# A gated cross-attention and expert block on eight cores: w2 loaded inside the scan, its squares by block products, sends regrouped, a shorter chain to the gates

## The chip, the cores and the metric

The kernel runs on the 8 cores of one Trainium2 chip. Each core has 4 of the 32 batches (tokens x and context, 128 x 256 each) and all weights. The metric is the device time of the slowest core in microseconds; lower is better.

## The reference, cut to what matters

```python
def align_one(small, large):            # context 128x256, layernorm(x) 128x256
    D = pairwise_euclidean(small, large)
    R = dtw_cost(D)                     # R[i,j] = D[i,j] + min(R[i-1,j], R[i,j-1], R[i-1,j-1])
    i, j, valid = backtrack(R)          # from the last cell, least of diagonal, up, left
    return zeros.at[j].add(small[i] * valid)
def ffn(X):                             # 8 experts, top 2, and one shared expert
    shared = silu(X @ sW1 + sb1) @ sW2 + sb2
    act = sqrt(softplus(X @ routing_W.T + expert_bias))
    combine = top2(act)                 # the two largest, others zero
    y_e = silu(X @ rW1[e] + rb1[e]) @ rW2[e] + rb2[e]
    return shared + sum_e combine[:, e] * y_e
x = x + tanh(g_xattn) * align(ctx, layernorm(x))
x = x + tanh(g_ffn) * ffn(layernorm(x))
```

## The kernel before

One program per core, with a hand-written stream for each engine and semaphores between them; nothing reorders the code, so the order within an engine is that of its text. The stages:

**Set-up.** SP loads the tokens `xt` and contexts `ct`, then w1 (L326, L328) and w2 (L329, L330; 1.15 MB). PE turns contexts and tokens and forms the squared distances; ACT takes roots (L526) in three groups of batches, (0), (1, 2) and (3), into `Dst`. Eight transfers from SBUF to SBUF, four batches by two sides of 35 KB, carry `Dst` to `Dall`, where each of 128 lanes holds a strip of the table. They are issued by `send` (L312 to L315), which first waits for its group of roots:

```python
eng.wait_ge(dst_r, QB * (1 + ROOTS.index(next(pair for pair in ROOTS if b in pair))))
lane = QUAD * b + SIDE * side
eng.dma_start(Dall[lane:lane + QB, 1:W + 1, :], Dst[:, b, side, :]).then_inc(done, 16)
```

SP sends batches 0 and 1, POOL (2, 0), (2, 1), (3, 0), ACT (3, 1). After its spread tables DVE squares w1 in two halves (L1278) and ACT squares w2 in two halves (L537); both feed `wpart`, whose columns PE totals (L969, L970) for the scales of the 16-bit halves that the weights are split into.

**Scan.** 70 steps (L1314), each on DVE: a minimum (L1321), a scan along the strip (L1327), a shuffle to the next lane (L1330). Every second step also works on a second table (L1283, L1288, L1297), for which ACT makes `run_add` (L609). Step 0 waits for all eight sends. Beside it, in ACT's loop over m (one round for two steps), the weights' halves are made, and PE makes the tables for the walk, `tables(g)` for g from 0 to 15 (L955, L956, eight matmuls each), with weight transfers through PSUM (`take_high`, L946) and `fill` between them.

**Walk.** After the best cell (L1359 to L1365) DVE follows the path in 63 steps, L1383. PE then turns it into `pHigh` and `pLow` (L1035 to L1040), DVE makes masks, PE the aligned sums.

**Gates.** DVE takes mean and variance (L1402, L1406), POOL adds the epsilon (L485) and takes the power -1/2 (L487). DVE makes the logits (L1427 to L1434) and their magnitude `mag` (L1438), ACT exp and log, DVE softplus and the top two (L1457 to L1472), POOL their roots (L490), and DVE the gates (L1474 to L1480). The gates go to PE in three bfloat16 parts, each a rounding and a residue:

```python
nc.vector.tensor_copy(cfb[:, :, 2:5, :], gate[:, :, :].unsqueeze(2).to_broadcast([P, B, 3, E])).then_inc(rt, 1)
link(nc.vector.tensor_tensor(res[:, :, :], gate[:, :, :], cfb[:, :, 2, :], ALU.subtract))
nc.vector.tensor_copy(cfb[:, :, 1:6:4, :], res[:, :, :].unsqueeze(2).to_broadcast([P, B, 2, E])).then_inc(rt, 1)
```

(L1484 to L1490, with one more pair.) PE turns them (L1136) and spreads one gate row per expert (L1120, `gate_rows`). POOL's L405 takes the low halves of the hidden values of each expert in the same stretch.

**Experts and output.** `hidden`, `silu`, `high_halves`, `gated` and `second` (L1107, 12 matmuls an expert) run over nine experts, slot 0 being the shared one. `second(0)` is dealt out around the turning of the gates. DVE adds the residual (L1512, two batches at once), SP stores two batches at once (L344).

## Time and profile before

| | us |
|---|---|
| median of 3 runs (132.27 to 132.59) | 132.36 |
| profiled execution | 132.03 |
| its span, slowest cores 5 and 6 | 130.2 |
| spans of cores 0 to 7 | 129.0, 128.9, 129.9, 129.1, 129.0, 130.2, 130.2, 128.2 |
| PE busy | 99.6 (76%) |
| DVE busy | 104.3 (80%) |
| ACT busy | 92.0 (71%) |
| POOL busy | 62.3 (48%) |
| first step of the scan, cores 0 to 7 | 23.3, 23.8, 23.9, 24.2, 24.2, 24.4, 24.5, 23.8 |

The profile's times are those of one execution and of its slowest core, counted from the first instruction. The 1.8 us between span and execution lie outside all instructions. Busy time is no cause by itself; what counts is who is waited for in each stage. "PEclk" is the clock that TensorE was granted, 1.00 being 2.4 GHz and 0.50 being 1.2 GHz.

### The profile page before, as it was taken

To read this page: it belongs to the slowest core of one execution; us is meant where nothing else is said; L and a number is where in the kernel's file an instruction comes from. 1 tells how busy PE (TensorE), PEld (TensorE's weight loads), DVE (VectorE), ACT (ScalarE), POOL (GpSimd) and SP (SyncE) were. 2 spreads that over 40 slices of the span, in tenths; PEclk is the share of its full clock that TensorE was granted. 3 is DMA by queue.
4 is the path that set the end of the run, shared out by engine and by line. 5 is a ranking of instruction groups with operands and counts; after the bars stand their busy time and mean duration, and the time that the engine had idled before them with its cause. 6 is when DMAs were issued, how large, how long until landed. Compare 5 with 4: busy or idle time off the path is not lost.

```text
span 130.2 us, 2879 instructions; the slowest of 8 cores (128.2 to 130.2 us)
## 1 busy us (share of the span) xinstructions
PE 99.6 (76%) x781; PEld 72.2 (55%) x781; DVE 104.3 (80%) x736; ACT 92.0 (71%) x231; POOL 62.3 (48%) x107
## 2 busy tenths in 40 slices
PE   3999620079985265489939999997898998999980
PEld 3899620077434152446717564354587996686760
DVE  6587596499969999999998999999958599886231
ACT  3455777096379998876787999996776584977400
POOL 7459089012860000000003999999994252585620
PEclk9999985555599955558997799999999999999999
DMA  3889943000000000000000000000000000000004
GB/s 101 194 229 232 293 65 36 4 3 0 3 0 0 0 3 0 0 8 0 0 3 5 0 3 0 0 0 9 2 5 0 0 5 0 0 5 0 0 0 161
DMA packets 6349, 4.45 MB, mean 34 GB/s; under 512 B 1232, under 2 KB 6310, under 8 KB 6334
## 3 DMA queue, kind: packets, MB, share of 16 engines
q1 hardware_dynamic: 5808, 3.97, 11.7%
q10 hardware_dynamic: 334, 0.19, 0.8%
q0 software_dynamic: 192, 0.11, 0.7%
q8 instruction: 6, 0.10, 0.3%
q14 instruction: 9, 0.07, 0.2%
HBM read 3.43 MB, written 0.52 MB: 30 GB/s over the span
## 4 chain that ended last, share of the span: by engine, by line
DVE 49%; PE 32%; DMA 5%; issue 4%; POOL 4%; ACT 3%; DVEq 0%; POOLq 0%
DVE junk L1383 16%; PE bank L1107 9%; DMA Dall<-Dst 5%; PE bank L825 5%; DVE RL L1297 4%; DVE arena L1330 4%; PE bank L932 4%; DVE arena L1321 4%; DVE arena L1327 3%; PE bank L924 3%; DVE run_min L1305 3%; DVE run_min L1283 3%; DVE LF L1288 2%; PE bank L864 2%; ACT Dst L526 2%
## 5 line engine op out<-in xcount | busy, mean ns | idle before, releaser
L1383 DVE SCALAR_TENSOR_TENSOR junk<-bank,VZ,table 128x128 f32<-128x128 f32 x63 | 22.1, 350 | 2.4
L405 POOL TENSOR_TENSOR b2rest<-b,b2part 9x256 f32<-9x256 f32 x1 | 0.7, 657 | 32.1 <-ACT b2part L676 32.1
L1327 DVE TENSOR_TENSOR_SCAN arena<-arena,Dall 128x33 f32<-128x33 f32 x70 | 14.9, 213 | 0.0
L405 POOL TENSOR_TENSOR Dall<-xnT,Dall 128x512 f16<-128x512 f32 x9 | 10.4, 1156 | 8.1 <-ACT Dall L802 6.7
L1321 DVE TENSOR_TENSOR arena<-arena 128x32 f32<-128x32 f32 x70 | 11.9, 170 | 2.9 <-DMA Dall<-Dst 2.8
L609 ACT ACTIVATE run_add<-LF 128x64 f16<-128x64 f16 x35 | 9.1, 261 | 7.1 <-DVE LF L1288 6.9
L1107 PE MATMUL bank<-w,Dall 128*128 128x256 f16 x108 | 13.0, 273 | 0.1
L955 PE MATMUL bank<-RL,spreadM 128*128 128x128 f16 x64 | 10.7, 247 | 2.2 <-DVE RL L1297 2.1
L405 POOL TENSOR_TENSOR made<-xn,made 128x384 f16<-128x384 f32 x13 | 11.7, 909 | 0.1
L1107 PEld LDWEIGHTS bank<-w,Dall 128*128 128x128 f16 x108 | 10.0, 98 | 2.6 <-issue 1.2
L566 ACT CAST made<-bank 128x384 f16<-128x384 f32 x24 | 11.4, 474 | 0.0
L1297 DVE TENSOR_TENSOR_SCAN RL<-run_add,run_min 128x66 f16<-128x66 f16 x35 | 9.8, 279 | 1.2 <-ACT run_add L609 1.1
L956 PE MATMUL bank<-RL,spreadM 128*128 128x128 f16 x64 | 10.7, 248 | 0.0
L618 ACT ACTIVATE table<-bank 128x512 f16<-128x512 f32 (+1 forms) x17 | 9.7, 576 | 1.3 <-PE bank L956 1.3
L825 PE MATMUL bank<-ident,ones 128*128 128x128 f32 x38 | 8.6, 360 | 2.2 <-POOL ones L360 2.2
L1330 DVE STREAM_SHUFFLE arena<-arena 128x1 f32<-128x1 f32 x68 | 9.8, 144 | 0.0
L898 PE MATMUL bank<-w,xTs 128*128 128x384 f16 x24 | 9.3, 387 | 0.3 <-ACT w L571 0.3
L924 PE MATMUL bank<-ident,sq 128*128 128x128 f32 x16 | 3.8, 431 | 7.4 <-ACT sq L545 7.4
L899 PE MATMUL bank<-w,xTs 128*128 128x384 f16 x24 | 9.1, 377 | 0.0
L900 PE MATMUL bank<-w,xTs 128*128 128x384 f16 x24 | 9.0, 376 | 0.0
L955 PEld LDWEIGHTS bank<-RL,spreadM 128*128 128x128 f16 x64 | 6.9, 109 | 3.7 <-DVE RL L1297 3.4
L825 PEld LDWEIGHTS bank<-ident,ones 128*128 128x128 f32 x38 | 7.4, 262 | 2.8 <-POOL ones L360 2.2
(305 smaller groups left out, 331.7 us busy)
## 6 DMA issues: line engine op xcount, KB each, us to landing
w1f<-L_ffn_rW SPq DMA_DIRECT2D x2, 512.0 KB, 7.7
w2f<-L_ffn_rW SPq DMA_DIRECT2D x1, 1024.0 KB
xt<-x SPq DMA_DIRECT2D x4, 128.0 KB, 3.9
out<-sq SPq DMA_DIRECT2D x2, 256.0 KB, 2.3
ct<-ctx SPq DMA_DIRECT2D x3, 128.0 KB, 4.8
Dall<-Dst SPq DMA_DIRECT2D x4, 35.0 KB
...
```

The lines of the kernel that those rows point to most:

```text
L405: return nc.gpsimd.tensor_tensor(o, whole, high, ALU.subtract)
L566: nc.scalar.copy(item_half(n, 0), item_bank(n)).then_inc(high_r, 1)
L618: nc.scalar.activation(table[:, rows, :].rearrange("p i (q w) -> p q i w", q=QB), pTab[g % 3].rearrange("p q (i w) -> p q i w", i=GROUP)[: ...
L825: nc.tensor.matmul(o, ones[:, :], ident[:, :], start=True, stop=True)
L955: nc.tensor.matmul(pTab[g % 3][:, q, :], spreadM[:, 0, q, :], RL[:, rows, 0:W], start=True, stop=False)
L956: mm = nc.tensor.matmul(pTab[g % 3][:, q, :], spreadM[:, 1, q, :], RL[:, rows, 1:W + 1], start=False, stop=True)
L1107: mm = nc.tensor.matmul(pY[k], halves[:, s % 3, a, S * k:S * k + S], w2[:, b, (s - 1) % NE, :], start=(s == 0 and k % 2 == 0 and (a, b) == ...
L1297: nc.vector.tensor_tensor_scan(RL[:, rows, :].rearrange("p t w -> p (t w)"), run_add[:, rows, :].rearrange("p t w -> p (t w)"), run_min[:, ...
L1321: nc.vector.tensor_tensor(M[:, t, 1:W + 1], R[:, t, 1:W + 1], R[:, t, 0:W], ALU.min).then_inc(mrow, 1)
L1327: nc.vector.tensor_tensor_scan(R[:, t + 1, :], M[:, t, :], Dall[:, :, t], BIG, ALU.min, ALU.add).then_inc(costs, 1)
L1330: nc.vector.stream_shuffle(M[:, t + 1, 0:1], R[:, t, W:W + 1], shift[1]).then_inc(mrow, 1)
L1383: nc.vector.scalar_tensor_tensor(out=junk[:, :], in0=far_iota, scalar=VH[:, i + 1:i + 2], in1=table[:, i, :], op0=ALU.is_le, op1=ALU.mult, ...
```

## The change

1. w2's two loads go out from SP behind its sends, once step 0 of the scan has run, on a semaphore of their own.
2. The sends: POOL takes (0, 0), (0, 1), (1, 0), SP (1, 1), (2, 0), (2, 1), ACT (3, 0), (3, 1).
3. w1's squares go from DVE to ACT, ahead of a table load. w2's squares on ACT are gone: PE adds up the 18 products of w2's 128x128 blocks with themselves in one PSUM tile, three after each of tables 3 to 8; DVE multiplies by the identity with accumulation ahead of step 52 (`trace`), PE totals over the partitions after tables 11, ACT copies the total in round 31, POOL makes w2's scale from it, behind its other scales.
4. Gates: masks wait for `pHigh` alone; DVE adds the epsilon; the logits are scaled by `back` first and by `rstd2` batch by batch; the second of the top two is no longer freed of the first by a subtraction, a maximum takes the place of the sum; the three roundings and residues become four operations of two tensors. Two clock-raising matmul groups are dropped, and `second(0)` for batches 2 and 3 comes behind the turning of the gates.
5. End: the last expert takes the batches in the order 0, 2, 1, 3 and waits from the third on for an output, which is made and stored batch by batch, by SP and ACT in turn.

```diff
@@ send and stores
+        LAST_ORDER = (0, 2, 1, 3)
+        def store(eng, n):
+            k = LAST_ORDER[n]
+            eng.wait_ge(o_r, n + 1)
...
@@ sync
-            sync.dma_start(w2f[:, E, :], sW2).then_inc(w_in, 16)
-            sync.dma_start(w2f[:, 0:E, :], rW2.rearrange("e h d -> h e d")).then_inc(w_in, 16)
...
-            for b in range(B // 2):
-                for side in range(2):
-                    send(sync, b, side, dall[0])
+            for b, side in ((1, 1), (2, 0), (2, 1)):
+                send(sync, b, side, dall[0])
+
+            sync.wait_ge(costs, 1)
+            sync.dma_start(w2f[:, E, :], sW2).then_inc(w2_in, 16)
+            sync.dma_start(w2f[:, 0:E, :], rW2.rearrange("e h d -> h e d")).then_inc(w2_in, 16)
...
-            for k in range(0, B, 2):
-                sync.wait_ge(o_r, k // 2 + 1)
-                sync.dma_start(o_v[:, k:k + 2, :], ot[:, k:k + 2, :]).then_inc(o_out, 16)
-            sync.wait_ge(o_out, 16 * (B // 2))
+            for n in (0, 2):
+                store(sync, n)
+            sync.wait_ge(o_out, 16 * B)
...
@@ gpsimd
-            for b, side in ((2, 0), (2, 1), (3, 0)):
+            for b, side in ((0, 0), (0, 1), (1, 0)):
                 send(pool, b, side, dall[1])
...
+            pool.wait_ge(w2t_r, 1)
+            own(nc.gpsimd.tensor_scalar(w2sum[:, :], w2sum[:, :], 1e-20, None, ALU.max))
+            own(nc.gpsimd.tensor_tensor(wscale[:, 2:3], w2sum[:, :], neghalf[:, 0:1], ALU.pow))
...
-                nc.gpsimd.tensor_scalar(var3[:, two], mv2[:, two, 1], unscale2[:, 0:1], LN_EPS, ALU.mult, ALU.add).then_inc(ve2, 1)
@@ scalar
-            send(act, 3, 1, dall[2])
+            for side in range(2):
+                send(act, 3, side, dall[2])
+            weight_squares(0, w1flat[:, HALVES[0]], 0, 0)()
+            weight_squares(1, w1flat[:, HALVES[1]], 1, 0)()
             nc.scalar.preload_act_table_set("silu_and_others")
...
-            weight_squares(0, w2flat[:, HALVES[0]], 0, 2)()
-            weight_squares(1, w2flat[:, HALVES[1]], 1, 2)()
...
+                elif m == 31:
+                    act.wait_ge(w2t_ps, 1)
+                    nc.scalar.copy(w2sum[:, :], w2_total).then_inc(w2t_r, 1)
@@ tensor
+            def gram_blocks(blocks):
+                pe.wait_ge(w2_in, 32)
+                pe.wait_ge(far_r, 1)
+                for c in blocks:
+                    mm = nc.tensor.matmul(gram, w2flat[:, P * c:P * c + P], w2flat[:, P * c:P * c + P], start=(c == 0),
+                                          stop=(c == WHOLE // P - 1), skip_group_check=True)
+                if blocks[-1] == WHOLE // P - 1:
+                    mm.then_inc(gram_ps, 1)
...
+            GRAM_AFTER = {g: range(3 * (g - 3), 3 * (g - 2)) for g in range(3, 3 + WHOLE // P // 3)}
...
                 tables(g)
+                if g in GRAM_AFTER:
+                    gram_blocks(GRAM_AFTER[g])
+                elif g == 11:
+                    w2_squares_total()
...
-                for k in batches:
+                for n, k in enumerate(LAST_ORDER if s == NE - 1 else batches):
+                    if s == NE - 1 and n >= 2:
+                        pe.wait_ge(o_r, n - 1)
...
-            pe.wait_ge(rB_r, 2)
-            raise_clock(2)
...
-            pe.wait_ge(pre_r, 2)
-            second(0, (B // 2,), False)
-            pe.wait_ge(rt, 4)
+            pe.wait_ge(rB_r, 2)
+            pe.wait_ge(rt, 5)
...
-            second(0, range(B // 2 + 1, B), False)
+            pe.wait_ge(pre_r, 2)
+            second(0, range(B // 2, B), False)
@@ vector
-            dve.wait_ge(w1_in, 16 * (1 + KT))
-            for part, half_of in enumerate(HALVES):
-                nc.vector.scalar_tensor_tensor(out=vjunk[part], in0=w1flat[:, half_of], scalar=1.0, in1=w1flat[:, half_of],
-                                               op0=ALU.mult, op1=ALU.mult, accum_out=wpart[:, part, 0:1]).then_inc(w1sq_r, 1)
...
+            def trace():
+                dve.wait_ge(gram_ps, 1)
+                nc.vector.scalar_tensor_tensor(out=junk[:, :], in0=gram, scalar=1.0, in1=ident[:, :], op0=ALU.mult,
+                                               op1=ALU.mult, accum_out=w2part[:, 0:1]).then_inc(trace_r, 1)
...
+                if t == TRACE:
+                    trace()
...
-            dve.wait_ge(vT, 1)
+            dve.wait_ge(vH, 1)
...
+                nc.vector.tensor_scalar(var3[:, two], mv2[:, two, 1], unscale2[:, 0:1], LN_EPS, ALU.mult, ALU.add).then_inc(ve2, 1)
...
+            nc.vector.tensor_scalar(lgs[:, 1, :, :], lgs[:, 0, :, :], back[:, 1:2], None, ALU.mult).then_inc(lg_r, 1)
             dve.wait_ge(lg_r, 2)
...
+            for k in range(B):
+                dve.wait_ge(rs2, k // 2 + 1)
+                nc.vector.scalar_tensor_tensor(out=lg[:, k, :], in0=lgs[:, 1, k, :], scalar=rstd2[:, k:k + 1],
+                                               in1=ebias[:, :], op0=ALU.mult, op1=ALU.add).then_inc(lg_r, 1)
...
-            link(nc.vector.tensor_tensor(oh2[:, :, :], oh2[:, :, :], oh[:, :, :], ALU.subtract))
...
-            nc.vector.tensor_tensor(gate[:, :, :], oh[:, :, :], oh2[:, :, :], ALU.add).then_inc(rt, 1)
+            nc.vector.tensor_tensor(gate[:, :, :], oh[:, :, :], oh2[:, :, :], ALU.max).then_inc(rt, 1)
...
-            nc.vector.tensor_copy(cfb[:, :, 2:5, :], gate[:, :, :].unsqueeze(2).to_broadcast([P, B, 3, E])).then_inc(rt, 1)
+            gates3 = gate[:, :, :].unsqueeze(2).to_broadcast([P, B, 3, E])
+            nc.vector.tensor_tensor(cfb[:, :, 2:5, :], gates3, gates3, ALU.max).then_inc(rt, 1)
             dve.wait_ge(rt, 2)
...
+            nc.vector.tensor_tensor(res[:, :, :], gate[:, :, :], cfb[:, :, 2, :], ALU.subtract).then_inc(rt, 1)
+            nc.vector.tensor_tensor(cfb[:, :, 1:6:4, :], gate[:, :, :].unsqueeze(2).to_broadcast([P, B, 2, E]),
+                                    cfb[:, :, 2:4, :], ALU.subtract).then_inc(rt, 1)
+            dve.wait_ge(rt, 4)
+            nc.vector.tensor_tensor(cfb[:, :, 0, :], res[:, :, :], cfb[:, :, 1, :], ALU.subtract).then_inc(rt, 1)
```

What stands in a row on the engines, at three places. First ACT ahead of the scan, where `Dst` holds the distances, and `made` takes squares that nobody reads; before:

```order
L526 ACTIVATE Dst<-d 32x2x64 x4
L315 DMA Dall<-Dst 4x32x70
L599 ACT_TABLE_LOAD
L602 COPY bank<-iotaL 128x128
L537 ACTIVATE made,wpart<-w2f 128x1152 x2
L609 ACTIVATE run_add<-LF 128x2x32
```

and now:

```order
L538 ACTIVATE Dst<-d 32x2x64 x4
L318 DMA Dall<-Dst 4x32x70 x2
L549 ACTIVATE made,wpart<-w1f 128x1152 x2
L614 ACT_TABLE_LOAD
L617 COPY bank<-iotaL 128x128
L622 ACTIVATE run_add<-LF 128x2x32
```

ACT issues two sends in a row, and the squares stand ahead of the table load, of w1 in place of w2.

Second PE in the scan: the end of `tables(3)` and what follows, `RL` and `spreadM` being the tables' operands and `w2f` the loaded w2; before:

```order
L955 MATMUL bank<-RL,spreadM 128x128
L956 MATMUL bank<-RL,spreadM 128x128
L946 MATMUL bank<-w,less_identh 128x512
L955 MATMUL bank<-RL,spreadM 128x128
L956 MATMUL bank<-RL,spreadM 128x128
```

and now:

```order
L973 MATMUL bank<-RL,spreadM 128x128
L974 MATMUL bank<-RL,spreadM 128x128
L1002 MATMUL bank<-w2f 128x128 x3
L964 MATMUL bank<-w,less_identh 128x512
L973 MATMUL bank<-RL,spreadM 128x128
L974 MATMUL bank<-RL,spreadM 128x128
```

Three block products have come in between a table and the next `take_high`.

Third DVE from the statistics to the gates' parts `cf`; before:

```order
L1470 TENSOR_TENSOR oh<-eq,sorted_key 128x32
L1472 TENSOR_TENSOR oh<-oh 128x32
L1474 SCALAR_TENSOR_TENSOR oh<-oh,hscale,root 128x32
L1477 SCALAR_TENSOR_TENSOR oh<-oh,hscale,root 128x32
L1480 TENSOR_TENSOR gate<-oh 128x32
L1444 TENSOR_TENSOR arena<-bank,Dall 128x512
L1484 CAST cf<-gate 128x4x24
L1486 TENSOR_TENSOR res<-gate,cf 128x32
L1487 CAST cf<-res 128x4x2x8
L1489 TENSOR_TENSOR res<-res,cf 128x32
L1490 CAST cf<-res 128x4x8
```

and now:

```order
L1512 TENSOR_TENSOR oh<-eq,sorted_key 128x32
L1515 SCALAR_TENSOR_TENSOR oh<-oh,hscale,root 128x32
L1518 SCALAR_TENSOR_TENSOR oh<-oh,hscale,root 128x32
L1521 TENSOR_TENSOR gate<-oh 128x32
L1486 TENSOR_TENSOR arena<-bank,Dall 128x512
L1526 TENSOR_TENSOR cf<-gate 128x4x24
L1528 TENSOR_TENSOR res<-gate,cf 128x32
L1529 TENSOR_TENSOR cf<-gate,cf 128x4x2x8
L1532 TENSOR_TENSOR cf<-res,cf 128x4x8
```

The subtraction on `oh` is gone; the copies of the gates (CAST) are operations of two tensors, and the residues no longer lie in a chain of five but of three.

## Rows read from the trace of the kernel before

**Rows 1.** The page's chain that ended last, shares of the span by engine.
```profile
DVE 49%; PE 32%; DMA 5%; issue 4%; POOL 4%; ACT 3%; DVEq 0%; POOLq 0%
```

**Rows 2.** Windows view, core 6: stretch, length, busy time (instructions) of PE, PEld, DVE, ACT, POOL, PEclk.
```profile
38.00:67.00 29.00, 19.03 (x153) 12.69 (x154) 28.49 (x326) 25.01 (x68) 0.37 (x3) 0.76 0.01 1
```

**Rows 3.** Chain of waits before the scan: start, us, what.
```profile
18.27 6.14 DMA Dall<-Dst
```

**Rows 4.** All instructions of line L315 (the sends): issue to landing.
```profile
DMA to landing us min/median/max: 3.4/4.1/6.1
```

**Rows 5.** Timeline of ACT before the scan: start, us, engine, line, operation, out<-in, shapes.
```profile
17.31 0.66 ACTq L315 DMA_DIRECT2D Dall<-Dst  x1
...
19.59 1.16 ACT L537 ACTIVATE made<-w2f 128x1152 f32<-128x1152 f32 x1
```

**Rows 6.** DMA view: queues in 17.5 to 19.5, 19.5 to 21.5, 21.5 to 23.5 (with 40 slices).
```profile
q1 hardware_dynamic: 249, 0.07, 26.1%
...
q1 hardware_dynamic: 74, 0.02, 12.4%
q10 hardware_dynamic: 40, 0.01, 7.5%
...
DMA  0010440103401521130102202120111000000000
...
q10 hardware_dynamic: 87, 0.02, 12.9%
```

**Rows 7.** Timeline of DVE before the scan.
```profile
20.31 1.35 DVE L1278 SCALAR_TENSOR_TENSOR made<-w1f 128x1152 f32<-128x1152 f32 x1
...
24.49 0.19 DVE L1321 TENSOR_TENSOR arena<-arena 128x32 f32<-128x32 f32 x1 [2.82 <-DMA Dall<-Dst]
```

**Rows 8.** Timeline of DVE in the walk.
```profile
82.67 0.35 DVE L1383 SCALAR_TENSOR_TENSOR junk<-bank,VZ,table 128x128 f32<-128x128 f32 x1
...
83.33 0.64 DVE L1377 TENSOR_TENSOR outg<-gtanh,wback 128x2 f32<-128x2 f32 x1
```

**Rows 9.** Groups of PE's instructions in 26 to 32: shapes, count, busy us, mean ns, idle before.
```profile
L924 PE MATMUL bank<-ident,sq 128*128 128x128 f32 x16 | 3.8, 431 | 7.4 <-ACT sq L545 7.4
```

**Rows 10.** Timeline of PE in the scan, between table matmuls L955 and L956.
```profile
46.74 0.61 PE L946 MATMUL bank<-w,less_identh 128*128 128x512 f16 x1 [2.26 <-ACT w L561]
...
52.96 0.39 PE L946 MATMUL bank<-w,less_identh 128*128 128x256 f16 x1 [1.54 <-ACT w L561]
...
53.90 0.31 PE L956 MATMUL bank<-RL,spreadM 128*128 128x128 f16 x1
```

**Rows 11.** Windows view, core 6, a stretch of the scan (columns as in rows 2).
```profile
49.00:52.00 3.00, 1.75 (x11) 0.87 (x9) 3.00 (x35) 2.67 (x8) 0.00 (x0) 0.50 0.00 0
```

**Rows 12.** Timeline of DVE: step 52 of the scan.
```profile
55.37 0.17 DVE L1321 TENSOR_TENSOR arena<-arena 128x32 f32<-128x32 f32 x1
```

**Rows 13.** Timeline of DVE in the gates.
```profile
102.56 0.19 DVE L1438 SCALAR_TENSOR_TENSOR mag<-lg 128x32 f32<-128x32 f32 x1
...
106.22 0.19 DVE L1472 TENSOR_TENSOR oh<-oh 128x32 f32<-128x32 f32 x1
...
106.90 0.19 DVE L1480 TENSOR_TENSOR gate<-oh 128x32 f32<-128x32 f32 x1
...
107.61 0.87 DVE L1484 CAST cf<-gate 128x96 bf16<-128x96 f32 x1
...
108.74 0.20 DVE L1487 CAST cf<-res 128x64 bf16<-128x64 f32 x1
```

**Rows 14.** Timeline of POOL in the gates.
```profile
101.25 0.70 POOL L487 TENSOR_TENSOR rstd<-var,neghalf 128x2 f32<-128x2 f32 x1
...
107.26 1.15 POOL L405 TENSOR_TENSOR Dall<-xnT,Dall 128x512 f16<-128x512 f32 x1 [1.22 <-ACT xnT L808]
```

**Rows 15.** Timeline of PE after the gates.
```profile
110.88 0.60 PE L1120 MATMUL bank<-cfT,sel 24*128 24x512 bf16 x2
```

**Rows 16.** Timeline of DVE at the end.
```profile
125.96 1.41 DVE L1512 SCALAR_TENSOR_TENSOR sq<-bank,outg,xt 128x512 f32<-128x512 f32 x2 [4.02 <-PE bank L1107]
```

100 lines of the change are left out of this document (48 added, 52 removed).

## The prediction

> **What bounds the kernel now.** I began with the chain that ended last: DVE has half of it, PE a third, and one transfer, the distances from `Dst` to `Dall`, has 5% [rows 1]. Then each stretch of the slowest core, 6. In the scan DVE is busy 28.49 of 29 us [rows 2], so what DVE gains or loses there, and what moves its first step, moves the end. That first step waits for the last of eight sends: POOL's third, issued at 18.27, lands 6.14 us later [rows 3], and L1321 starts at 24.49 after 2.82 us of waiting [rows 7]. After scan and walk a serial chain of small DVE operations makes the gates, through which PE's L1136 and L1120 are released [rows 15]; from there PE sets the pace of the experts until the output (L1512 [rows 16], then the stores of L344).
>
> The profiled execution took 132.03 us, the median is 132.36. I work on the profiled one (span 130.2) and put the sum on the median.
>
> **Start of the scan.** Four things change there. (1) w2 (1.15 MB) leaves SP's queue ahead of the sends. (2) The sends: SP 4, POOL 3, ACT 1 become SP 3, POOL 3, ACT 2, and POOL takes the two of the first batch, so that its last issue moves from 18.27 [rows 3] to about 16.7. ACT's only send was issued at 17.31 and held it 0.66 [rows 5], so its second goes out at 17.97, now the last of all. (3) DVE's two squares of w1 (L1278, 1.34 each) go to ACT; DVE was done with them by 21.7, before that wait [rows 7], so that is worth nothing by itself. (4) ACT squares w1 (two, 1.16 and a short read each, as L537 was for w2) ahead of its table load and its copy, and no longer squares w2. Load and copy filled the 1.62 us from the end of its send to L537 at 19.59 [rows 5]: ACT is ready at 18.63 + 2.6 + 1.62 = 22.9, and DVE first wants it over 1 us after the scan's start; hidden.
>
> When does the last send land? Sends took 3.4 to 6.1 us from issue [rows 4]. Five of the eight go by hardware queues (q1 SP, q10 ACT), 128 packets each, before and after: 640. In 17.5 to 19.5 these queues moved 249 + 5 packets, 127 a us; in 19.5 to 21.5 only 74 + 40, and q10's last 87 came after 21.5 [rows 6]. The fast stretch is the one with a full queue, so I take its rate: 640 / 127 = 5.0 us from about 16.9 (SP's first send now waits for the second group of distances, and its first packets follow an issue by about 1 us) gives 21.9. From the last packet to the landing I count 1.3 us: the transfers ran dry at about 23.1 (33 of the 40 slices [rows 6]), and 18.27 + 6.14 is 24.41. Landing, and start, at 23.2: **1.3 us gained**. Bounds: as fast as POOL's best (3.4 from 17.97 gives 21.4, 3.0 gained); as slow as q10 was in its own last stretch, 87 packets in some 1.5 to 2 us, 44 to 58 a us, for its 256 packets from 19.4: last packet 23.8 to 25.2, start 25.1 to 26.5, 0.6 to 2.0 lost. I stay near the fast rate since q1, with several sends behind each other, kept it, and since L1278 and POOL's sends, which ran beside the slow stretch, are gone or earlier.
>
> By the packets 26.1% of 16 engines were at work for q1 in 17.5 to 19.5, 4.2 engines [rows 6]. The Trainium skill ("DMA: Bandwidth & Descriptors", section "Why a DMA increments its semaphore by 16 and not by 1") says that a hardware queue splits a transfer over k engines, k dividing the slowest dimensions, and takes the lowest-numbered ones, while a software queue rotates. By that rule, with which the trace's 4.2 agrees, the five sends of SP and ACT all share four engines, and moving one from SP to ACT adds no engine.
>
> **Scan loop.** One operation is added on DVE: the trace of the w2 products, a SCALAR_TENSOR_TENSOR over 128x128 with accumulation, ahead of step 52. Its like is L1383, 0.35 us [rows 8]. DVE has no slack there, so **+0.35** (by the rows 0.35; 0.25 if its start overlaps, 0.45 if its end doesn't). It also waits for PE's 18 block products, three after each of the tables 3 to 8. The like of such a product: L924's 16 fp32 instructions (two to a product) hold PE 3.8 us at 1.2 GHz, 0.47 a product [rows 9]; at 2.4 GHz half, 0.24: 8.5 or 4.2 us in all. They fit where PE sat idle before L946: 2.26 at 46.74, 1.54 at 52.96 [rows 10]. At 2.4 GHz the last three come behind tables(8), whose last matmul starts at 53.90 [rows 10], and end at 54.8; step 52 starts at 55.37 [rows 12]: no wait. But core 6 had 1.2 GHz in 49 to 52 [rows 11]. At that pace, walked through the rows (products, tables and L946 in turn from 47.9 on), the last ends near 57.0: a wait of 1.5. The products change what PE does in just that stretch, so its clock may go either way; I take no wait, since PE would have to stay at half speed for all of it, and keep 1.5 for the range. SP's late w2 loads have until tables(3), some 18 us; they take none of DVE's time. ACT's one copy and POOL's changed place are outside the chain: POOL was busy 0.37 of 29 us [rows 2].
>
> **Gates.** Variance by DVE instead of POOL's L485 lets L487 start 0.17 earlier than 101.25 [rows 14], and rstd2 now enters one link later (4 short operations, of which two wait): one link less. A link of these small operations is 0.19 and a gap, 0.22 (L1472 [rows 13]). mag, at 102.56, comes at 102.18, **0.38** earlier. L1472 itself goes, **0.22** [rows 13]. So the gate comes at 106.3 instead of 106.90. What it releases: L1484 CAST began at 107.61 and took 0.87 where its like L1487 takes 0.20 [rows 13]: it ended with POOL's L405, 107.26 to 108.41 [rows 14]. So did L1377, a TENSOR_TENSOR of two columns with both inputs in SBUF: 0.64 [rows 8]. After the change the first copy is a TENSOR_TENSOR at 107.0, a hair before POOL's L405 (107.06, since silu(0) comes 0.2 earlier behind its table load), and the three residues, all with two SBUF inputs, fall under it: held until 108.3, done at 108.95 instead of 109.4. The transposes L1136 then precede 12 instead of 9 L1107 matmuls (3 more at 0.11), so L1120 comes at 110.68 for 110.88 [rows 15]: **0.2 gained**, which PE, never idle for long from there, hands to the end. The price of a residue that isn't held is 0.2 each: done at 107.85, L1120 at 109.64, 1.24 gained.
>
> The Trainium skill ("SBUF — State Buffer", section "Who interferes with whom") says that a DVE instruction with two SBUF inputs contends with a GpSimd instruction that reads SBUF and that the second to issue "fully blocks". By it the new operations are no freer than the CAST was, 0.2 gained; were only casts held, it would be 1.24. L1377's 0.64 agrees with the page.
>
> The signal vH: masks also wait for work on ACT and PE that is later: 0. The dropped clock-raising matmuls ahead of L1128 free PE where it was waiting for DVE: 0.
>
> **End.** Two stores of 256 KB become four of 128 KB from SP and ACT, and DVE's L1512 (0.7 each, ending 127.37 [rows 16]) becomes four halves, with PE waiting for the first two before it takes the last two: the last store goes out 0.3 later, and is half as large: **0, between -0.3 and +0.3**.
>
> **Sum:** -1.3 + 0.35 - 0.2 = -1.15: 132.03 becomes 130.9, the median **131.2**.
>
> **Rivals.**
> (a) Residues not held by POOL: 1.04 more, 130.2. Against it L1377 and L1484; for it, that the order of start within 0.06 us decides. 0.14.
> (b) The sends are free of each other: last packet at 20.7, start 22.0, 2.5 gained, 130.0. For it the 3.4 us landing [rows 4]. 0.12.
> (c) PE stays at 1.2 GHz and DVE waits up to 1.5 at step 52: 131.6 to 132.7. For it rows 11. 0.12.
> (d) The sends land as before, and the new operation costs 0.35 and the gates give 0.2: 132.5. 0.08.
> (e) Slower: ACT's queue has its own pace and now carries two sends. At 44 to 58 packets a us the scan starts at 25.1 to 26.5: 133.1 to 134.5. The change turns slower once the scan starts after 24.49 - 0.15 = 24.34. For it q10's 87 packets after 21.5 with q1 idle [rows 6]. 0.10.
> Forecast 0.38; mixtures 0.06.
>
> **Chances.** A measurement of this kernel can tell about 0.3%, 0.4 us. Faster: forecast, a, b, a part of c and of the mixtures, 0.70. Same: d and half of c, 0.16. Slower: e and the rest, 0.14. The range leaves out e's worse half and a with b together: 129.7 to 133.1.
>
> **What would show it.** L1321's counterpart starting at 23.0 to 23.8 (b: 22.0, e: over 24.4), after a transfer from ACT or SP; one 0.35 us trace operation in the scan without idle time ahead of it (c: with up to 1.5); a first copy of the gates at 107.0 less 0.95, residues of 0.6 or more beside POOL's L405 and of 0.2 elsewhere (a: 0.2 all); last store issued to landed in about 2 us. I am wrong if the start of the scan isn't set by the number of packets and their order of issue at all.

## The result: 134.0 us for 132.4, and the profile after

The changed kernel takes 134.0 us (median of 4 runs, 133.42 to 134.21) for 132.37 (132.27 to 132.59): ratio 1.013, 95% interval 1.009 to 1.017. That is 1.3% slower and clear of the noise, where 131.2 was forecast, and outside the range of 129.7 to 133.1. In many of the later executions the cores of a die had a lower clock than the others; stages are then read from the cores at full clock alone, and where too few executions were left for a ratio, the lowest time is given.

The span grew from 130.2 to 131.6 us and the slowest core is now 7. By stages, each the median of the 8 cores and, beside it, of core 6 ("scan" from the start of its first step to that of its last; the walk, PE's last matmul and DVE's last output are taken by their ends, the other marks by their starts):

| stage | before | after | difference | core 6 |
|---|---|---|---|---|
| first step of the scan | 24.05 | 26.05 | +2.00 | +1.79 |
| scan | 39.96 | 40.08 | +0.12 | -1.05 |
| walk's end to mag | 6.74 | 6.53 | -0.21 | -0.20 |
| mag to gate | 4.34 | 4.11 | -0.23 | -0.23 |
| gate to first gate row | 3.98 | 4.34 | +0.36 | +0.35 |
| gate row to PE's last matmul | 15.63 | 16.19 | +0.56 | +0.57 |
| then to DVE's last output | 0.86 | 0.59 | -0.27 | -0.27 |
| then to the end | 2.93 | 2.55 | -0.38 | -0.23 |

The walk takes what it took before. So one stage lost 2 us. The scan won back 1.0 to 1.3 on the three cores that were slow in it before (2, 5 and 6), but core 7, which had been quick (39.95), now takes 41.28 and is the slowest for it. From the walk on gains and losses of 0.2 to 0.6 nearly cancel. Set slowest core against slowest core, 6 before and 7 after, the scan starts 1.65 later, lasts as long (41.17 and 41.28), and the rest gives 0.4 back: 1.4 us of span.

The page after: the chain by engine and line, where the transfer now has a share of 6% [rows 1 had DMA at 5% in all], and the group of the scan's first operation (busy, mean ns, idle before it and what ended that).

```profile
DVE 46%; PE 31%; DMA 10%; issue 5%; ACT 4%; SPq 1%; POOL 1%; ACTq 1%; DVEq 0%
DVE junk L1423 16%; PE bank L1146 9%; DMA Dall<-Dst 6%; PE bank L1118 5%; DVE RL L1328 4%; DVE arena L1370 4%; PE bank L950 4%; DMA xt<-x 4%; DVE arena L1361 4%; PE bank L942 3%; DVE run_min L1336 3%; DVE run_min L1314 3%; ACT Dst L538 2%; DVE LF L1319 2%; PE bank L882 2%
...
L1361 DVE TENSOR_TENSOR arena<-arena 128x32 f32<-128x32 f32 x70 | 12.7, 182 | 7.0 <-DMA Dall<-Dst 7.0
```

DMA's 10% includes 4% of loading x; before, no load was among the chain's largest parts. The wait ahead of the first step is 7.0 us where it was 2.8; 2.7 of that is only that DVE no longer squares w1 there.

The chain of waits of core 7 ahead of the scan (start, us, what), to be laid beside [rows 3]:

```profile
17.32 0.67 ACTq L318
...
18.03 7.99 DMA Dall<-Dst
...
26.14 0.20 DVE arena L1361
```

ACT's second send, issued at 18.03 (17.97 was forecast), lands 7.99 us later; POOL's third took 6.14 before. The DMA view in four stretches, 17.5 to 19.5, 19.5 to 21.5, 21.5 to 23.5 and 23.5 to 25.5, of core 6, and the last stretch of core 0 (queue, packets, MB, share of 16 engines), to be laid beside [rows 6]:

```profile
q1 hardware_dynamic: 181, 0.05, 33.5%
...
q10 hardware_dynamic: 116, 0.03, 23.3%
q1 hardware_dynamic: 77, 0.02, 12.4%
...
q1 hardware_dynamic: 118, 0.03, 20.9%
q10 hardware_dynamic: 93, 0.02, 13.5%
...
q10 hardware_dynamic: 55, 0.01, 11.9%
...
q1 hardware_dynamic: 60, 0.02, 14.0%
```

Before, 185 of the 640 packets had gone by 17.5, 455 were left, and the last went at 23.0. Now nearly all 640 are still to come at 17.5: on core 6 q1 and q10 together move 91, 97 and 106 a us in the first three stretches, never before's 127, and ACT's queue (q10) has 55 left after that. Which queue comes last differs: on cores 0, 2 and 4 ACT's packets are through at 22.5 to 23.5 and SP's (q1) run on to 24.2 to 25.6. The start is late on these cores as well (26.6, 25.4 and 26.0).

The scan, core 6, by windows (us, busy time of PE, PEld, DVE, ACT and POOL, PEclk), where [rows 11] had 0.50:

```profile
46.00:49.00 3.00, 1.99 (x23) 1.74 (x23) 3.00 (x36) 2.70 (x7) 0.00 (x0) 1.00 0.01 3
49.00:52.00 3.00, 2.43 (x25) 1.95 (x22) 3.00 (x35) 2.35 (x7) 0.00 (x0) 1.00 0.00 0
52.00:55.00 3.00, 1.72 (x18) 1.34 (x16) 3.00 (x37) 2.48 (x7) 0.00 (x0) 1.00 0.02 5
```

TensorE has 2.4 GHz throughout. On all eight cores after, it rises once in the scan and stays up for 34 us or more; before, it fell back after 10.2 us to 1.2 GHz for 14 to 17. Step 52 and the trace of the products on DVE, with the nearest row in [rows 8]:

```profile
55.87 0.29 DVE L1349 SCALAR_TENSOR_TENSOR junk<-bank,ident 128x128 f32<-128x128 f32 x1
56.08 0.09 DVE L1349 DVE_READ_ACCUMULATOR junk<-bank,ident 128x1 f32 x1
56.08 0.20 DVE L1361 TENSOR_TENSOR arena<-arena 128x32 f32<-128x32 f32 x1
```

0.29 us, and no idle time ahead of it: the products were there. The gates on DVE, against [rows 13]:

```profile
103.13 0.19 DVE L1480 SCALAR_TENSOR_TENSOR mag<-lg 128x32 f32<-128x32 f32 x1
...
107.24 0.19 DVE L1521 TENSOR_TENSOR gate<-oh 128x32 f32<-128x32 f32 x1
107.35 0.68 DVE L1486 TENSOR_TENSOR arena<-bank,Dall 128x512 f32<-128x512 f32 x1
107.95 1.14 DVE L1526 TENSOR_TENSOR cf<-gate 128x96 bf16<-128x96 f32 x1
109.13 0.19 DVE L1528 TENSOR_TENSOR res<-gate,cf 128x32 f32<-128x32 f32 x1
109.24 0.23 DVE L1529 TENSOR_TENSOR cf<-gate,cf 128x64 bf16<-128x64 f32 x1
109.50 0.20 DVE L1532 TENSOR_TENSOR cf<-res,cf 128x32 bf16<-128x32 f32 x1
```

POOL and PE beside it, against [rows 14, 15]:

```profile
107.82 1.15 POOL L416 TENSOR_TENSOR Dall<-xnT,Dall 128x512 f16<-128x512 f32 x1 [1.23 <-ACT xnT L824]
```

```profile
109.85 0.38 PE L1171 MATMUL bank<-identb,cf 128*51 128x128 bf16 x4 [1.14 <-DVE cf L1532]
110.16 1.48 PE L1146 MATMUL bank<-w,Dall 128*128 128x256 f16 x12
111.58 0.60 PE L1159 MATMUL bank<-cfT,sel 24*128 24x512 bf16 x2
```

The first part of the gates (L1526) takes 1.14 us and ends just after POOL's L416 does (108.97); the three operations behind it are free and short. PE then has twelve matmuls behind the turning of the gates (L1171), where it had nine, and the gate row (L1159) comes 4.34 us after the gate.

The end, against [rows 16] (DVE, PE and the queues of SP and ACT):

```profile
126.33 0.88 DVE L1552 SCALAR_TENSOR_TENSOR sq<-bank,outg,xt 128x256 f32<-128x256 f32 x2 [3.69 <-PE bank L1146]
126.84 1.51 SPq L326 DMA_DIRECT2D out<-sq  x2
...
126.88 0.89 PE L1146 MATMUL bank<-w,Dall 128*128 128x256 f16 x6 [0.32 <-DVE sq L1552]
127.24 1.52 ACTq L326 DMA_DIRECT2D out<-sq  x2
...
127.48 0.88 DVE L1552 SCALAR_TENSOR_TENSOR sq<-bank,outg,xt 128x256 f32<-128x256 f32 x2 [0.27 <-PE bank L1146]
```

PE waits 0.32 us for DVE's first output and is through 0.56 later than before, counted from the gate row; its four stores land 1.8 to 2.2 us after issue.

### The profile page after: what moved, and what is told of

Its sections match the earlier page's. It is cut to its first block, busy times and chain, and to the rows that moved or that the text cites. A ratio compares the mean times of both kernels' runs of the same rounds, so it can differ in the third digit from the quotient of the medians.

```text
span 131.6 us, 2961 instructions; the slowest of 8 cores (129.3 to 131.6 us)
## 1 busy us (share of the span) xinstructions
PE 98.6 (75%) x815; PEld 72.9 (55%) x815; DVE 103.6 (79%) x739; ACT 92.4 (70%) x232; POOL 61.0 (46%) x107
## 4 chain that ended last, share of the span: by engine, by line
DVE 46%; PE 31%; DMA 10%; issue 5%; ACT 4%; SPq 1%; POOL 1%; ACTq 1%; DVEq 0%
DVE junk L1423 16%; PE bank L1146 9%; DMA Dall<-Dst 6%; PE bank L1118 5%; DVE RL L1328 4%; DVE arena L1370 4%; PE bank L950 4%; DMA xt<-x 4%; DVE arena L1361 4%; PE bank L942 3%; DVE run_min L1336 3%; DVE run_min L1314 3%; ACT Dst L538 2%; DVE LF L1319 2%; PE bank L882 2%
## 5 line engine op out<-in xcount | busy, mean ns | idle before, releaser
L1361 DVE TENSOR_TENSOR arena<-arena 128x32 f32<-128x32 f32 x70 | 12.7, 182 | 7.0 <-DMA Dall<-Dst 7.0
L1367 DVE TENSOR_TENSOR_SCAN arena<-arena,Dall 128x33 f32<-128x33 f32 x70 | 15.7, 225 | 0.0
L416 POOL TENSOR_TENSOR Dall<-xnT,Dall 128x512 f16<-128x512 f32 x9 | 10.4, 1157 | 8.3 <-ACT Dall L818 6.9
L416 POOL TENSOR_TENSOR made<-xn,made 128x384 f16<-128x384 f32 x13 | 11.7, 914 | 0.2 <-ACT xn L563 0.2
L1328 DVE TENSOR_TENSOR_SCAN RL<-run_add,run_min 128x66 f16<-128x66 f16 x35 | 10.2, 292 | 1.2 <-ACT run_add L622 1.0
L942 PEld LDWEIGHTS bank<-ident,sq 128*128 128x128 f32 x16 | 3.5, 330 | 13.1 <-ACT sq L557 13.1
L1370 DVE STREAM_SHUFFLE arena<-arena 128x1 f32<-128x1 f32 x68 | 10.6, 156 | 0.0
L973 PE MATMUL bank<-RL,spreadM 128*128 128x128 f16 x64 | 8.9, 221 | 2.2 <-DVE RL L1328 2.2
L843 PE MATMUL bank<-ident,ones 128*128 128x128 f32 x34 | 7.4, 352 | 2.2 <-POOL ones L371 2.2
L916 PE MATMUL bank<-w,xTs 128*128 128x384 f16 x24 | 8.4, 349 | 1.0 <-ACT w L583 1.0
L974 PE MATMUL bank<-RL,spreadM 128*128 128x128 f16 x64 | 8.9, 221 | 0.0
L916 PE MATMUL bank<-w,cTs 128*128 128x384 f16 x24 | 7.9, 329 | 1.2 <-ACT xn L563 0.6
L917 PE MATMUL bank<-w,xTs 128*128 128x384 f16 x24 | 8.4, 351 | 0.0
L918 PE MATMUL bank<-w,xTs 128*128 128x384 f16 x24 | 8.4, 348 | 0.0
```

Of the source, the lines that this page charges most:

```text
L416: return nc.gpsimd.tensor_tensor(o, whole, high, ALU.subtract)
L916: nc.tensor.matmul(o, lhsT(0, i), rhs(0, i), start=(i == 0), stop=False)
L942: mm = nc.tensor.matmul(o[:, DM * (b % 2) + P * i:DM * (b % 2) + P * i + P], xc[:, b, P * i:P * i + P], ident[:, :], start=(b % 2 == 0 and ...
L1328: nc.vector.tensor_tensor_scan(RL[:, rows, :].rearrange("p t w -> p (t w)"), run_add[:, rows, :].rearrange("p t w -> p (t w)"), run_min[:, ...
L1361: nc.vector.tensor_tensor(M[:, t, 1:W + 1], R[:, t, 1:W + 1], R[:, t, 0:W], ALU.min).then_inc(mrow, 1)
L1367: nc.vector.tensor_tensor_scan(R[:, t + 1, :], M[:, t, :], Dall[:, :, t], BIG, ALU.min, ALU.add).then_inc(costs, 1)
```

## The experiments

### What delays the sends

Theory A: the new order of the sends alone. Theory B: w2's removal or the squares of w1 on ACT beside the transfers. First the kernel before with nothing changed but the sends (here and below, step 0's wait counts follow the number of sends of each queue):

```diff
-            for b in range(B // 2):
-                for side in range(2):
-                    send(sync, b, side, dall[0])
+            for b, side in ((1, 1), (2, 0), (2, 1)):
+                send(sync, b, side, dall[0])
...
-            for b, side in ((2, 0), (2, 1), (3, 0)):
+            for b, side in ((0, 0), (0, 1), (1, 0)):
...
-            send(act, 3, 1, dall[2])
+            for side in range(2):
+                send(act, 3, side, dall[2])
```

> The kernel before with the eight sends dealt out as in the changed kernel (POOL 3 of batches 0 and 1, SP 3, ACT 2), w2's loads still ahead of them and all squares where they were. The changed kernel's scan starts at 26.05 (median of the cores) for 24.05 before. Theory A, the sends' new order alone does that (five hardware sends that now all start behind the second group of distances, 640 packets between 17.0 and 25.0 us): start near 26, time 1.5 to 2 us above before, 134. Theory B, w2's removal or ACT's squares of w1 beside the transfers do it: start stays near 24, time 132.4.

Measured: 134.2 us as the lowest (before 131.7 beside it), start of the scan 25.8. Then the reverse, the changed kernel with these lines as before:

> The changed kernel with the sends as before (SP 4, POOL 3, ACT 1); w2 late, block products, squares of w1 on ACT, gates and end as changed. Theory A: scan starts at 24.0 or a little earlier, since nothing is queued ahead of SP's sends, and the kernel comes to 134.0 - 2.0 = 132.0 or below. Theory B: start stays near 26, 134.

Measured: 130.9 and 131.8 as the lowest two, start 23.40. Theory A holds twice, and theory B falls: with the old order the rest of the change starts the scan 0.65 earlier than the kernel before. Ten more traces with the old order and w2 late, all further down, start it at 23.4 to 23.8 (median of all eleven 23.5).

Next, which part of the new order. In the changed kernel, (3, 0) from ACT to SP:

```diff
-            for b, side in ((1, 1), (2, 0), (2, 1)):
+            for b, side in ((1, 1), (2, 0), (2, 1), (3, 0)):
...
-            for side in range(2):
+            for b, side in ((3, 1),):
```

> The changed kernel with send (3, 0) moved from ACT to SP: SP 4, ACT 1, POOL's three of batches 0 and 1 kept. If ACT's queue with two sends is what is slow (its packets ran to 24.9, those of SP to 23.5), the start comes back to about 24.5 and 1.5 us are won. If the five hardware sends share one pace (640 packets at 80 a us from 17.0 on), the start stays at 25.8 to 26.3 and the time at 134.

Measured: start 24.44, 132.8 us as the lowest. The first of the two expectations came, and the shared pace of 80 a us did not: the same five hardware sends, 640 packets, are through in 17.0 to 23.8 instead of 17.1 to 24.9, 95 a us for 84, and the first step follows the last packet by 0.6 us instead of 1.1. So ACT's second send costs 1.6 us, and the other 0.9 (24.44 against 23.5) is that POOL has the first batch and SP begins with the second. Then five sends on POOL, two on SP and one on ACT:

```diff
-            for b, side in ((1, 1), (2, 0), (2, 1)):
+            for b, side in ((1, 1), (2, 1)):
...
-            for b, side in ((0, 0), (0, 1), (1, 0)):
+            for b, side in ((0, 0), (0, 1), (1, 0), (2, 0), (3, 0)):
```

> The changed kernel with five sends on POOL ((0,0), (0,1), (1,0), (2,0), (3,0)), two on SP, one on ACT. By the shared pace of the hardware queues, 384 packets at 80 a us from 17.0 are through at 21.8, landed at 23.1; POOL's fifth goes out near 18.5 and lands 3.5 to 5.3 us later, 22 to 23.8. Start 23.2 to 23.8, time 131.2 to 131.8. If POOL's own sends slow each other, the start stays above 24.5.

Measured: ratio 1.011 (1.0075 to 1.0145), start 25.4, where 23.2 to 23.8 was expected. The hardware queues' 384 packets are through at 21.7 to 22.9 (71 a us in the median), but POOL's own last ones leave at 22.5 to 23.7, and the scan starts 2.1 to 2.3 behind them on seven of the cores. POOL is no way out.

Last, w2's place. The changed kernel with the old sends, and w2's loads ahead of them:

```diff
+            sync.dma_start(w2f[:, E, :], sW2).then_inc(w2_in, 16)
+            sync.dma_start(w2f[:, 0:E, :], rW2.rearrange("e h d -> h e d")).then_inc(w2_in, 16)
             sync.wait_ge(dall_init, 2)
...
-            sync.wait_ge(costs, 1)
-            sync.dma_start(w2f[:, E, :], sW2).then_inc(w2_in, 16)
-            sync.dma_start(w2f[:, 0:E, :], rW2.rearrange("e h d -> h e d")).then_inc(w2_in, 16)
```

> The changed kernel with the old sends and w2's loads ahead of SP's sends, as before. With the loads late the scan starts at 23.40 (median), before at 24.05. If w2's 1.15 MB ahead of the sends cost that, the start is 24.05 again and SP's first send has its first packets at 15.4 instead of 14.8; if the squares taken from DVE cost it, the start stays at 23.4.

Measured: start 24.09 for 23.40, 24.05 before; ratio to the kernel before 0.995 (0.992 to 0.998). SP's first packets leave at 14.7 to 16.1 (median 15.25) with w2 ahead and at 14.2 to 15.6 (median 14.85) without. Loading w2 late is worth some 0.6 us (0.3 to 0.7 by the eleven traces with it late, each against 24.09); the squares taken from DVE are worth nothing at this place.

| sends | w2 | start of the scan | hardware packets, first to last (medians of 8 cores) | packets a us |
|---|---|---|---|---|
| as before | before them | 24.05, 24.09 | 15.3 to 23.0 | 85 |
| as before | late | 23.4 to 23.8 | 14.9 to 22.4 | 85 |
| POOL first, ACT 1 | late | 24.44 | 17.0 to 23.8 | 95 |
| POOL first, ACT 2 | late | 26.05 | 17.1 to 24.9 | 84 |
| POOL first, ACT 2 | before them | 25.82 | 17.2 to 24.9 | 83 |

In four of the five rows the 640 packets take 7.4 to 7.8 us, 83 to 87 a us in the median (single cores 79 to 99). On all 88 cores of the eleven traces with the old order and w2 late the first step follows the last of these packets by 1.0 to 1.1 us, while POOL's last large packet lies 1.9 to 3.5 ahead of it. That points to the end of the hardware packets as what sets the start, though the chain of [rows 3] names POOL's third send. What moved the start is when the first packet goes, and ACT's second send. Why that send costs pace wasn't tried.

### What the clock does to the scan

The old-sends kernel was quick in the gates and at the start, but six of its cores had scans of 41.4 to 41.8 us and two of 40.05. The waits in 27 to 40 us (engine, line waited for, us, times, longest), first of a slow core, 3, then of a quick one, 2:

```profile
ACT cTs L579 <- PE bank L950: 3.2, 2, 2.4
...
DVE RL L1328 <- ACT run_add L622: 1.6, 2, 0.9
```

```profile
ACT cTs L579 <- PE bank L950: 1.0, 2, 0.5
```

The slow core's PE had 1.2 GHz until 35.4; the quick one rose at 29.1. The wait begins with L950, eight fp32 products, 5.57 us at the lower clock, on which ACT's `cTs` waits, and `run_add` behind that in ACT's order. So PE was given work before the scan:

```diff
+            pe.wait_ge(d2_r, 2 * B)
+            raise_clock(28, bank[4][:, 0:P])
             fill(0)
             fill(1)
```

> The changed kernel with the old sends, and PE doing 28 products of ones and identity (0.23 us each at 2.4 GHz, 0.47 at 1.2) into a free PSUM bank between the distances and the scan, where it otherwise idles from 15.7 to 25.9. In the run with the old sends six cores rose to 2.4 GHz only at 34.6 to 35.9 and their scan takes 41.4 to 41.8 us, two at 29 to 30 and theirs takes 40.05. Theory C, these 1.6 us are ACT waiting for L950 (8 products, 5.6 us at 1.2 GHz) and DVE for ACT's run_add: with PE at 2.4 GHz at 31, all eight scans take 40.0 to 40.1, time 1.2 to 1.6 below that run's fast ones (130.9 to 131.8), so about 130. Theory D, the wait has another cause than the clock, or work ahead doesn't raise it: scans stay at 41.6, time as it was.

Measured: the clock now stayed up to 23.7 to 26.0, but fell then, and was back at 29.3 and 29.4 on two cores (scans 40.05) and at 33.9 to 35.4 on six (41.3 to 41.7). It doesn't help the kernel, but the eight scans sort by the clock's rise again, the two that were back early being the quick ones. With 42 products, PE at work until 25.4, and with second(0) as in f_hi below:

> A combination: the changed kernel with the old sends, PE kept at work before the scan (42 products of ones and identity instead of 28, so up to about 25 us), and second(0) for batches 2 and 3 ahead of the turning of the gates, the products with the high halves first, before POOL's low halves are there. Old sends: start 23.4 for 24.05 in the kernel before. If the granted clock stays up or is back by 31 us, scans take 40.05 on all cores. Gate to first gate row 3.8 to 3.95 for 4.34. Sum against the fast runs of before, 132.0: start -0.65, slow scans -1.2, mag and gate -0.44, gate row -0.1, end -0.3, trace +0.1: 129.5 to 130. If the warm-up doesn't bring the clock back by 31, 130.7.

Measured: all eight cores have 2.4 GHz when the scan starts and through 34, and all eight scans take 40.04 to 40.14. The lowest of six executions is 130.27 us, with 132.06 as the lowest of before. Core 0, windows 28 to 31 and 31 to 34, then the same of core 3 of the old-sends kernel:

```profile
28.00:31.00 3.00, 2.20 (x12) 1.45 (x12) 3.00 (x34) 2.97 (x13) 1.10 (x3) 1.00 0.94 291
31.00:34.00 3.00, 3.00 (x8) 1.08 (x7) 3.00 (x36) 2.17 (x7) 2.50 (x8) 1.00 0.06 20
```

```profile
28.00:31.00 3.00, 2.75 (x13) 2.24 (x12) 3.00 (x36) 1.80 (x8) 0.33 (x2) 0.50 0.75 260
31.00:34.00 3.00, 2.96 (x4) 1.36 (x5) 3.00 (x34) 1.69 (x6) 2.74 (x5) 0.50 0.03 11
```

ACT is busy 2.97 and 2.17 of 3 us in the one and 1.80 and 1.69 in the other: that is its wait for PE.

Is it the products of w2 that keep the clock up later on, and is that worth anything? The old-sends kernel without 17 of the 18:

```diff
                 for c in blocks:
+                    if c < WHOLE // P - 1:
+                        continue
```

> The changed kernel with the old sends, leaving out 17 of the 18 block products of w2 (so its scale comes from one block only). Theory E, the products are what keeps TensorE at 2.4 GHz through the scan (one stretch of 34 to 38 us at full clock in every run with them, half clock for 14 to 17 us of the scan in every run without): the clock falls again at 39 to 46 for 14 to 17 us. The scan's length then tells what the clock is worth after 40 us: 40.1 or 41.6 as the rise before 31 or after 34 has it, nothing more, since DVE's only waits lie before 36.

Measured: the clock falls at 40.8 to 44.7 for 13.7 to 17.1 us on all six cores that were read, so in this kernel the products hold it up. (They don't on every core: in the run with five sends on POOL, which has all 18, cores 0 and 7 rose at 30.2 and 30.9 and fell twice in the scan, after 10.2 us each time, for 3.4 us; their scans took 40.13 and 40.11.) Three of the six, with a rise by 31.4, have scans of 40.04 to 40.09, the same as with all 18. The products cost nothing, and the clock that they keep is worth nothing there; in these runs the scan's length hangs on the clock before 35 us alone.

The trace made twice:

```diff
                 if t == TRACE:
                     trace()
+                    dve.wait_ge(trace_r, 1)
+                    trace()
```

> The changed kernel with the old sends and DVE's trace of the products made twice at step 52, one behind the other. One trace was forecast at 0.35 us; the scan with it grew only from 39.96 to 40.08. If a trace costs 0.35 to 0.4 and something else gives 0.25 back, the scan takes 40.4 to 40.5 on cores whose clock rises early; if it costs 0.12, 40.2.

Measured: 40.37 to 40.39 on the cores that rise early, 0.32 more than with one. The second also waits for the first, so one costs at most 0.32; step by step, steps 48 to 52 take 2.51 us with it and 2.30 without, 0.21. The scan has grown by only 0.12 since it is 0.1 to 0.15 ahead of the kernel before from step 20 to 28 on, where DVE's small waits of before (0.13 to 0.37 us a core) are gone down to 0.13.

### Gates

Second(0) for batch 2 back ahead of the turning, on the old-sends kernel:

```diff
+            pe.wait_ge(pre_r, 2)
+            second(0, (B // 2,), False)
             pe.wait_ge(rt, 5)
...
-            pe.wait_ge(pre_r, 2)
-            second(0, range(B // 2, B), False)
+            second(0, range(B // 2 + 1, B), False)
```

> The changed kernel with the old sends, and with the three matmuls of second(0) for batch 2 back ahead of the turning of the gates. In the changed kernel the step from gate to the first gate row takes 4.34 us for 3.98 before. If the three matmuls (0.11 each, 12 instead of 9 behind the turning) are the cause, it becomes 4.0; if the gates' copy that ends 0.27 later after the gate than before is, it stays at 4.34.

Measured: 3.94 us, 0.40 less. Three matmuls are 0.33 of it. The timeline of PE, core 6:

```profile
106.15 0.49 PE L1146 MATMUL bank<-w,Dall 128*128 128x256 f16 x3 [0.53 <-POOL Dall L417]
106.67 0.41 PE L1173 MATMUL bank<-identb,cf 128*51 128x128 bf16 x4
107.01 1.16 PE L1146 MATMUL bank<-w,Dall 128*128 128x256 f16 x9
108.10 0.60 PE L1159 MATMUL bank<-cfT,sel 24*128 24x512 bf16 x2
```

The order was the loss. The first row also shows what bounds now: PE waited 0.53 us for POOL's low halves. Next, the gates' parts ahead of normalised(1):

```diff
             nc.vector.tensor_tensor(gate[:, :, :], oh[:, :, :], oh2[:, :, :], ALU.max).then_inc(rt, 1)
-            normalised(1)
...
             nc.vector.tensor_tensor(cfb[:, :, 0, :], res[:, :, :], cfb[:, :, 1, :], ALU.subtract).then_inc(rt, 1)
+            normalised(1)
```

> The changed kernel with the old sends, and with DVE's normalised(1) (0.6 us) behind the gates' four parts instead of ahead of them. If the first part's 1.14 us are POOL's L416 holding it (which starts 0.58 after the gate, when the part hasn't begun), the part now begins 0.11 after the gate and takes 0.2 to 0.25, the residues are through by 0.8 to 1.0, and the first gate row comes up to 1.2 earlier: 3.1 to 3.4 instead of 4.34, unless POOL takes hold of a residue in turn. If the length is the operation's own, the part takes 1.14 again and nothing is won.

Measured: 5.04, a loss of 0.70. DVE and POOL, core 7:

```profile
106.11 0.26 DVE L1525 TENSOR_TENSOR cf<-gate 128x96 bf16<-128x96 f32 x1
106.41 0.19 DVE L1527 TENSOR_TENSOR res<-gate,cf 128x32 f32<-128x32 f32 x1
106.52 1.20 DVE L1528 TENSOR_TENSOR cf<-gate,cf 128x64 bf16<-128x64 f32 x1
107.75 0.20 DVE L1531 TENSOR_TENSOR cf<-res,cf 128x32 bf16<-128x32 f32 x1
107.86 0.68 DVE L1486 TENSOR_TENSOR arena<-bank,Dall 128x512 f32<-128x512 f32 x1
```

```profile
106.47 1.15 POOL L417 TENSOR_TENSOR Dall<-xnT,Dall 128x512 f16<-128x512 f32 x1 [1.23 <-ACT xnT L824]
```

The first part, begun 0.36 before POOL's operation, takes 0.26. The third, begun 0.05 after it, takes 1.20 and ends with it. So it is POOL's operation, not the kind of DVE's, and whichever of the parts meets it pays. The parts are through 2.06 after the gate instead of 2.46, but normalised(1) starts 1.97 after it instead of 0.11, and with it come expert 1's SiLU and the product that PE waits for next. PE waits 0.74 us for that product between two groups of matmuls, which costs more.

The Trainium skill says so ("SBUF — State Buffer", section "Who interferes with whom"): a DVE instruction with two SBUF inputs and a GpSimd instruction that reads SBUF exclude each other, and the one that comes second "fully blocks". The trace agrees where DVE comes second: 1.20 us, and 1.14 in the changed kernel. The 0.26 ahead of POOL only shows the operation's own length, as it was over before POOL began; that POOL would be held by DVE no run here shows.

Last, the products with the high halves, which don't need POOL, ahead of all:

```diff
+            pe.wait_ge(pre_r, 2)
+            pe.wait_ge(hi2_r, 1)
+            pe.wait_ge(w2l_r, len(BLOCKS))
+            for k in range(B // 2, B):
+                for b in range(2):
+                    nc.tensor.matmul(pY[k], halves[:, 0, 0, S * k:S * k + S], w2[:, b, NE - 1, :],
+                                     start=(k % 2 == 0 and b == 0), stop=False, skip_group_check=True)
+            pe.wait_ge(hl_r, 1)
+            for k in range(B // 2, B):
+                nc.tensor.matmul(pY[k], halves[:, 0, 1, S * k:S * k + S], w2[:, 0, NE - 1, :],
+                                 start=False, stop=False, skip_group_check=True)
             pe.wait_ge(rt, 5)
...
-            pe.wait_ge(pre_r, 2)
-            second(0, range(B // 2, B), False)
```

> The changed kernel with the old sends and, for batches 2 and 3 of second(0), the products with the high halves ahead of POOL's low ones and all of them ahead of the turning of the gates. If POOL's low halves bind this step, only 0.4 to 0.5 of the 4.34 us can be won: 3.87, time 0.45 below f_oldsends. If the order of PE alone bound it, eight products fewer would stand behind the turning and it would be 3.5.

Measured: 3.87; 131.24 us as the lowest, ratio to the kernel before 0.991 (0.985 to 0.997). PE now waits 0.33 us for the parts of the gates and, behind the turning, 0.18 for another of DVE's operations, so what bounds this step now is DVE, with what POOL holds back on it.

### The end

The old end on the old-sends kernel:

```diff
-                for n, k in enumerate(LAST_ORDER if s == NE - 1 else batches):
-                    if s == NE - 1 and n >= 2:
-                        pe.wait_ge(o_r, n - 1)
+                for k in batches:
...
-            for n in (0, 2):
-                store(sync, n)
+            for k in range(0, B, 2):
+                sync.wait_ge(o_r, k // 2 + 1)
+                sync.dma_start(o_v[:, k:k + 2, :], ot[:, k:k + 2, :]).then_inc(o_out, 16)
...
```

> The changed kernel with the old sends and the old end: two batches at once from PE to DVE and two stores of 256 KB from SP. From the first gate row to the last instruction the changed kernel takes 18.96 us at its quickest cores (16.19 + 0.59 + 2.18), the kernel before 19.2 (15.63 + 0.86 + 2.72). If the four small stores are what won 0.25, this has 19.2 again; if the stages differ by chance of the last landing, the two are equal.

DVE's output is again made two batches at once. Measured on two cores: 15.63 + 0.86 + 3.5 = 20.0 from gate row to end. That is above the 19.2 expected; before's cores spread from 19.2 to 20.2, those of the new end from 19.0 to 19.5. The new end saves some 0.3 us in the mean, with its matmuls later and its stores shorter; how much at the quickest is within its spread.

### The whole again

The base once more beside the two combinations:

> The changed kernel with the old sends, again, as the base for the next two on one chip. Start 23.4, scans 40.05 or 41.3 to 41.8 by the clock's rise, gate to first gate row 4.34. Undisturbed times 130.9 to 131.8, before 131.7 to 132.6 beside it: ratio 0.993 to 0.997.

Measured: ratio 0.991, but with an interval of 0.982 to 1.001; lowest 131.04.

> The same with PE kept at work before the scan by 42 products. If the clock's rise before 31 us is what sets the scan to 40.05 on every core, this is 1.2 to 1.6 below f_hi on its slowest core: 129.4 to 130.3 undisturbed, ratio to before 0.982 to 0.988. If the slowest core of f_hi is slow for another reason, the two are within 0.4.

Measured: lowest 130.99 (f_hi 131.24), where 129.4 to 130.3 was expected. The four cores read have spans of 127.6 to 128.2, the eight of f_hi 126.8 to 129.4: the 1.2 us on the slowest core are there in the trace, while the lowest times differ by 0.25. So f_hi beats both kernels, by 0.9% against before. That its matmul order adds to this is seen in the stage (3.87 for 4.34) and not in the time: the base has the same ratio, 0.991, with a wider interval. That keeping PE at work makes the whole faster still rests on single executions (130.27, 130.99) and stays open.

## Why the prediction failed, point by point

- **Start of the scan, forecast 1.3 gained, measured 2.0 lost.** This is the step that failed. It took the hardware queues' best two microseconds, 127 packets a us, as the pace of all 640. The measured pace is 84 a us. The trace of before already held nearly the same figure: 640 packets from 15.5 to 23.0 on core 6, 86 a us. With 84 and the forecast's own first packet at 16.9 the last goes at 24.5 and the scan starts at 25.8, 0.25 from what was measured.
- The forecast's first packet was right (16.9; 17.1 measured), but it wasn't set beside before's, 15.3. Its rule, put to the kernel before, gives 15.3 + 5.0 + 1.3 = 21.6 for a start of 24.05; that test would have shown the pace to be wrong. That POOL has the first batch and SP begins with the second costs 0.9 us, ACT's second send, which the forecast took as free, 1.6, and w2's late loads give some 0.6 back: together about the 2.0 measured.
- Rival (e) had the time (133.1 to 134.5) and the price of ACT's second send, but its mechanism, a pace of ACT's queue alone, only in part: ACT's 256 packets did go at 50 to 55 a us on seven of the eight cores, inside its 44 to 58, but on three of these SP's packets came last, with the start as late.
- The reason given against rival (e), that L1278 and POOL's sends ran beside the slow stretch, fell too: both are gone from there and the slow pace stayed.
- w2's removal from SP's queue, which the forecast gave no number of its own, is worth some 0.6.
- What the Trainium skill ("DMA: Bandwidth & Descriptors", section "Why a DMA increments its semaphore by 16 and not by 1") says on which engines a hardware queue takes stood in the forecast as a remark that changed no number. Sharing four engines fits the arrangements with 83 to 87 packets a us. It doesn't explain the one with 95, where the same five sends share the same engines and only one has moved from ACT to SP.
- **The trace, 0.35:** 0.21 to 0.32 measured; the scan as a whole grew by 0.12, as small waits went elsewhere in it. The products fit without a wait, as forecast, with the clock up; rival (c) did not come.
- **The clock** was in the forecast only as a risk. It gave core 6 1.05 us: it rose at 32.7 instead of 35.7, with the scan 1.8 later, and so ahead of L950. Seven of the eight cores rose by 32.8 after, where with the old sends, PE idle ahead of the scan, one to six of eight rise after 34 and wait. The late start alone doesn't bring the early rise: the kernel before with the new sends starts at 25.8, and six of its cores rise at 36.5 to 38.3, with scans of 41.1 to 41.7. What made after's seven rise early stays open.
- **Gates, 0.2 gained:** 0.21 + 0.23 - 0.36 = 0.08. The pieces: mag 0.21 for 0.38 (the four short operations in a row take 0.77 us, more than a link), the gate 0.23 for 0.22. That POOL holds the parts and eats most of the gain was right, but it was the first part and not the residues, since POOL's operation began 0.13 ahead of it and not 0.06 behind; the parts were through 2.46 after the gate, where 2.65 was forecast. PE began to turn them 0.15 behind their end instead of 0.05, and the three extra matmuls cost 0.3 as forecast. By the forecast's own terms (parts 0.45 earlier, matmuls 0.33 more) the gain was 0.12 and not 0.2. Rival (a)'s condition came true, as no residue was held, but its price didn't, since the first part was held in their place; and even the parts ahead of POOL's operation win nothing.
- **End, 0:** +0.56 - 0.27 - 0.38 by the medians, -0.09; +0.07 on core 6.
